# Quarter-row gather on 128 partitions, held weight loads and reordered evictions in a mixture-of-experts kernel

### What does this kernel compute?

```python
w = weights[conditions]                      # (32, 32, 32) out of (200, 32, 32)
xm = einsum('bct,bcd->bdt', x, w)            # the mixing; x is (32, 32, 256)
xf = xm.reshape(-1, 256)
scores = sigmoid(xf @ gate_w.T)              # 8 experts
_, sel = top_k(scores + expert_bias, 2)
for e in range(8):                           # rin = xf[token] * score
    h = silu(rin @ w1[e].T) * (rin @ w3[e].T)    # hidden 128
    out_sorted += m * (h @ w2[e].T)
routed = zeros.at[tok_idx].add(out_sorted)
shared = silu(xf @ sw1.T) * (xf @ sw3.T) @ sw2.T
return x + routed + shared
```

### Which lines change?

The gather takes quarter rows: the table is laid out so that row `s` of quarter `q` is at `q * 200 + s`, each of 128 partitions fetches one row of 256 elements (8 matrix rows, transposed in advance on the host), and GpSimd adds `(partition & 3) * 200` to the index. x is issued whole behind the index; the first weights, gate and bias are one transfer, issued once the gather is in. The warm-up has 13 matmuls instead of 30. ScalarE evicts the mixed tokens ahead of some weight casts. The first scale is loaded in two halves, ScalarE and VectorE trade output halves, and the last output bank is copied and stored in two pieces, the last one issued by ScalarE.

```diff
+QUARTERS = 4
+STATES = 200
+QROWS = CH // QUARTERS
+GATE_AT = WCOLS
+BIAS_AT = GATE_AT + KT * 8
+FIRST = BIAS_AT + 8
-WARM_UP = 30
+WARM_UP = 13
+FIRST_GROUP, SECOND_GROUP = slice(0, GT), slice(GT, TOKENS)
+LAST = (slice(GT, GT + GT // 2), slice(GT + GT // 2, TOKENS))
...
-        index_sb = sb("index_sb", [BATCH, 1], I32)
-        cond_rows = sb("cond_rows", [BATCH, CH, CH])
-        cond_turned = sb("cond_turned", [CH, CH, BATCH])
+        index_sb = sb("index_sb", [P, 1], I32)
+        quarter = sb("quarter", [P, 1], I32)
+        row_sb = sb("row_sb", [P, 1], I32)
+        cond_rows = sb("cond_rows", [P, QROWS * CH])
+        cond_turned = sb("cond_turned", [P, QROWS * CH])
+        first_in = sb("first_in", [P, FIRST])
...
-        turned = cond_turned[:].rearrange("c d (i j) -> c i d j", j=PER_TILE)
+        turned = cond_turned[:].rearrange("p (r i q) -> p i r q", r=QROWS, i=TILES)
+        def turned_block(g, j):
+            return turned[j * CH:(j + 1) * CH, g * GTILES:(g + 1) * GTILES]
         def diag_block(g, j):
-            return cond_diag[j * CH:(j + 1) * CH, g * GTILES:(g + 1) * GTILES, j * CH:(j + 1) * CH]
+            block = cond_diag[j * CH:(j + 1) * CH, g * GTILES:(g + 1) * GTILES, j * CH:(j + 1) * CH]
+            return block.rearrange("p i (r q) -> p i r q", q=QUARTERS)
...
             sp.dma_start(index_sb[:], index).then_inc(index_loaded, 16)
             sp.dma_start(x_in[:, 0:GTILES, :], x[:, 0:GTILES, :]).then_inc(x_loaded[0], 16)
-            sp.wait_ge(gather_started, 1)
             sp.dma_start(x_in[:, GTILES:TILES, :], x[:, GTILES:TILES, :]).then_inc(x_loaded[1], 16)
-            sp.dma_start(gate_in[:], gate).then_inc(gate_loaded, 16)
-            sp.dma_start(bias_sb[:], bias.partition_broadcast(P)).then_inc(gate_loaded, 16)
-            sp.dma_start(w_in[:, 0, :], weights[:, 0, :]).then_inc(shared_loaded, 16)
-            for e in (1, 1 + PAIRS):
+            sp.wait_ge(cond_gathered, 16)
+            sp.dma_start(first_in[:], first).then_inc(first_loaded, 16)
+            for e in (0, PAIRS):
                 sp.dma_start(w_in[:, e:e + PAIRS, :], weights[:, e:e + PAIRS, :]).then_inc(routed_loaded, 16)
...
+            leading, runner_up = expert_of(sp, 1), expert_of(sp, 2)
             sp.wait_ge(scale_written, 16)
-            load_scale(1, 0, first_scale_loaded)
-            load_scale(2, 1, scale_loaded)
+            for g, part in enumerate((FIRST_GROUP, SECOND_GROUP)):
+                load_scale(leading, 0, part, first_scale_loaded[g])
+            load_scale(runner_up, 1, slice(0, TOKENS), scale_loaded)
...
-            for g in range(GROUPS):
-                for m in range(KT):
-                    sp.wait_ge(result_ready[m], g + 1)
-                    sp.dma_start(out[:, m, g * GT:(g + 1) * GT],
-                                 result[:, m, g * GT:(g + 1) * GT]).then_inc(out_stored, 16)
+            for m, i, part in ((0, 1, FIRST_GROUP), (1, 1, FIRST_GROUP), (0, 2, SECOND_GROUP), (1, 2, LAST[0])):
+                sp.wait_ge(result_ready[m], i)
+                sp.dma_start(out[:, m, part], result[:, m, part]).then_inc(out_stored, 16)
...
         def _(pool):
+            pool.iota(quarter[:], pattern=[[0, 1]], base=0, channel_multiplier=1).then_inc(quarter_ready, 1)
             pool.wait_ge(index_loaded, 16)
+            pool.wait_ge(quarter_ready, 3)
+            pool.tensor_tensor(row_sb[:], index_sb[:], quarter[:], ALU.add).then_inc(row_ready, 1)
+            pool.wait_ge(row_ready, 1)
             pool.indirect_dma_start(
-                out=cond_rows[:].rearrange("b c d -> b (c d)"), out_offset=None,
-                in_=cond_w, in_offset=bass.IndirectOffsetOnAxis(ap=index_sb[:].bitcast(U32), axis=0),
-                engine_sem=gather_started,
+                out=cond_rows[:], out_offset=None,
+                in_=cond_w, in_offset=bass.IndirectOffsetOnAxis(ap=row_sb[:].bitcast(U32), axis=0),
             ).then_inc(cond_gathered, 16)
...
         def _(act):
-            act.copy(diag_block(0, 3), turned[:, 0:GTILES, :, 3]).then_inc(diag_ready[0], 1)
-            for j in (2, 3):
-                act.copy(diag_block(1, j), turned[:, GTILES:TILES, :, j]).then_inc(diag_ready[1], 1)
-            act.wait_ge(gate_loaded, 32)
+            for g in range(GROUPS):
+                for j in (2, 3):
+                    act.copy(diag_block(g, j), turned_block(g, j)).then_inc(diag_ready[g], 1)
+            def mixed_high(g, m):
+                act.wait_ge(mixed_ready, g * KT + m + 1)
+                act.copy(xt_hi[:, m, g * GT:(g + 1) * GT], out_ps[m][g][:]).then_inc(xt_hi_ready, 1)
+            mixed_high(0, 0)
+            act.wait_ge(first_loaded, 16)
             act.wait_ge(gate_zeroed, 1)
-            act.copy(gate_split[:, :, 0:EXPERTS], gate_in[:]).then_inc(gate_hi_ready, 1)
-            act.wait_ge(shared_loaded, 16)
-            w13_high(0, 0)
-            w2_high(0, 0)
-            for g in range(GROUPS):
-                for m in range(KT):
-                    act.wait_ge(mixed_ready, g * KT + m + 1)
-                    act.copy(xt_hi[:, m, g * GT:(g + 1) * GT], out_ps[m][g][:]).then_inc(xt_hi_ready, 1)
+            act.copy(gate_split[:, :, 0:EXPERTS], gate_in).then_inc(gate_hi_ready, 1)
+            mixed_high(0, 1)
+            w13_high_half(0, first_in, 0)
+            mixed_high(1, 0)
+            mixed_high(1, 1)
+            w13_high_half(0, first_in, 1)
+            w2_high(0, first_in)
...
-            for g in range(GROUPS):
-                act.wait_ge(summed, running * 8 + (2 * g + 1))
-                act.copy(result[:, 0, g * GT:(g + 1) * GT], out_ps[0][g][:]).then_inc(result_ready[0], 1)
+            act.wait_ge(summed, running * 8 + 2)
+            act.copy(result[:, 1, FIRST_GROUP], out_ps[1][0][:]).then_inc(result_ready[1], 1)
+            act.wait_ge(summed, running * 8 + 4)
+            for part in LAST:
+                act.copy(result[:, 1, part], out_ps[1][1][:, part.start - GT:part.stop - GT]).then_inc(result_ready[1], 1)
+            act.wait_ge(result_ready[1], 3)
+            act.dma_start(out[:, 1, LAST[1]], result[:, 1, LAST[1]]).then_inc(out_stored, 16)
...
         def _(dve):
             dve.memset(warm[:], 0.0).then_inc(warm_zeroed, 1)
+            dve.wait_ge(quarter_ready, 1)
+            dve.tensor_scalar(quarter[:], quarter[:], QUARTERS - 1, None, ALU.bitwise_and).then_inc(quarter_ready, 1)
+            dve.wait_ge(quarter_ready, 2)
+            dve.tensor_scalar(quarter[:], quarter[:], float(STATES), None, ALU.mult).then_inc(quarter_ready, 1)
             dve.memset(cond_diag[:], 0.0).then_inc(diag_zeroed, 1)
             dve.memset(gate_split[:].bitcast(F32), 0.0).then_inc(gate_zeroed, 1)
             dve.wait_ge(cond_gathered, 16)
-            dve.transpose(cond_turned[:], cond_rows[:].rearrange("b c d -> b d c")).then_inc(cond_turned_ready, 1)
+            dve.transpose(cond_turned[:], cond_rows[:]).then_inc(cond_turned_ready, 1)
...
-            for j in (0, 1, 2):
-                dve.tensor_copy(diag_block(0, j), turned[:, 0:GTILES, :, j]).then_inc(diag_ready[0], 1)
-            for j in (0, 1):
-                dve.tensor_copy(diag_block(1, j), turned[:, GTILES:TILES, :, j]).then_inc(diag_ready[1], 1)
+            for g in range(GROUPS):
+                for j in (0, 1):
+                    dve.tensor_copy(diag_block(g, j), turned_block(g, j)).then_inc(diag_ready[g], 1)
...
-            for g in range(GROUPS):
-                dve.wait_ge(summed, running * 8 + (2 * g + 2))
-                dve.tensor_copy(result[:, 1, g * GT:(g + 1) * GT], out_ps[1][g][:]).then_inc(result_ready[1], 1)
+            for g, part in enumerate((FIRST_GROUP, SECOND_GROUP)):
+                dve.wait_ge(summed, running * 8 + (2 * g + 1))
+                dve.tensor_copy(result[:, 0, part], out_ps[0][g][:]).then_inc(result_ready[0], 1)
```

More of the change, by code:

```diff
@@ L54, with adaln_ffn_kernel @@
 HBUFS = 4
-WARM_UP = 30
-def adaln_ffn_kernel(nc, x, index, cond_w, bias, gate, weights, residual, scratch, out):
+WARM_UP = 13
+FIRST_GROUP, SECOND_GROUP = slice(0, GT), slice(GT, TOKENS)
+LAST = (slice(GT, GT + GT // 2), slice(GT + GT // 2, TOKENS))
+def adaln_ffn_kernel(nc, x, index, cond_w, first, weights, residual, scratch, out):
     with ExitStack() as ctx:
@@ L70, in adaln_ffn_kernel @@
         x_in = sb("x_in", [P, TILES, DIM])
-        index_sb = sb("index_sb", [BATCH, 1], I32)
-        cond_rows = sb("cond_rows", [BATCH, CH, CH])
-        cond_turned = sb("cond_turned", [CH, CH, BATCH])
+        index_sb = sb("index_sb", [P, 1], I32)
[3 more added lines that the diff above has]
+        cond_turned = sb("cond_turned", [P, QROWS * CH])
         cond_diag = sb("cond_diag", [P, TILES, P])
-        gate_in = sb("gate_in", [P, KT, EXPERTS])
+        first_in = sb("first_in", [P, FIRST])
+        gate_in = first_in[:, GATE_AT:BIAS_AT].rearrange("p (k e) -> p k e", k=KT)
+        bias_sb = first_in[:, BIAS_AT:FIRST]
```

(106 more changed lines are left out.)

5 lines of the change are left out of this document (2 added, 3 removed).

### What did one profiled run look like?

One profiled execution on the slowest core, in us unless ns is written; L12 is line 12 of the kernel. 1 busy time (PEld: TensorE's weight loads), 2 busy tenths in 40 slices (PEclk: granted clock), 3 DMA queues, 4 the chain that ended last, 5 costly groups with the idle time before them and its releaser, 6 DMA issues.

```text
span 62.9 us, 905 instructions
## 1 busy us (share of the span) xinstructions
PE 57.1 (91%) x261; PEld 42.3 (67%) x261; DVE 40.4 (64%) x83; ACT 26.6 (42%) x53; POOL 15.8 (25%) x29
## 2 busy tenths in 40 slices
PE   2999995999999999999999999999999999999600
PEld 0334435997688575888887788887888888887200
DVE  3500498285059795945999999869397584886500
ACT  5400019966357248000881647137641265407300
POOL 1370000930000005300393066400940038400000
PEclk9999999999999999999999999999999999999998
DMA  0478799999980000388209740000000000000592
GB/s 0 115 258 289 138 412 414 430 414 446 396 360 16 0 8 13 94 245 211 117 16 274 195 193 0 0 0 0 10 5 0 0 0 10 0 0 0 224 361 82
DMA packets 2486, 9.03 MB, mean 144 GB/s; under 512 B 592, under 2 KB 656, under 8 KB 2096
## 3 DMA queue, kind: packets, MB, share of 16 engines
q1 hardware_dynamic: 2432, 8.83, 39.2%
q0 software_dynamic: 48, 0.13, 0.9%
HBM read 7.88 MB, written 1.08 MB: 142 GB/s over the span
## 4 chain that ended last, share of the span: by engine, by line
PE 78%; DMA 10%; DVE 5%; issue 1%
PE a_ps L576 23%; PE out_ps L599 22%; PE b_ps L576 22%; DMA cond_rows<-cond_w,index_sb 7%; PE out_ps L538 6%; DVE cond_turned L386 3%; DMA index_sb<-index 3%; PE a_ps L548 1%; PE b_ps L548 1%; DVE cond_diag L390 1%; DVE result L524 1%; PE out_ps L610 1%; PE out_ps L620 0%; PE out_ps L625 0%
## 5 line engine op out<-in xcount | busy, mean ns | idle before, releaser
L277 POOL TENSOR_TENSOR w_lo<-w_in,w_hi 128x256 fp32r<-128x256 f32 x12 | 9.7, 829 | 34.8 <-ACT w_hi L305 34.8
L318 ACT CAST hid_hi<-hidden 128x512 fp32r<-128x512 f32 x10 | 6.2, 621 | 10.3 <-DVE hidden L503 8.8
L530 PE MATMUL a_ps<-warm 128*128 128x512 bf16 x30 | 8.2, 442 | 1.2 <-DVE warm L382 1.2
L447 DVE TENSOR_TENSOR hid_lo<-hidden,hid_hi 128x512 fp32r<-128x512 f32 x10 | 7.9, 793 | 2.1 <-ACT hid_hi L318 2.1
L313 ACT ACTIVATE silu<-sa 128x512 f32<-128x512 f32 x8 | 5.1, 633 | 9.7 <-DVE sa L496 9.7
L496 DVE TENSOR_TENSOR sa<-a_ps,scale 128x512 f32<-128x512 f32 x8 | 5.5, 686 | 4.8 <-PE a_ps L576 3.2
L576 PE MATMUL a_ps<-xt_hi,w_hi 128*128 128x512 f32 x20 | 8.0, 398 | 0.1
L576 PE MATMUL b_ps<-xt_hi,w_hi 128*128 128x512 f32 x20 | 7.9, 397 | 0.0
L599 PE MATMUL out_ps<-hid_hi,w_hi 128*128 128x512 f32 x20 | 7.9, 396 | 0.0
L599 PE MATMUL out_ps<-hid_hi,w_lo 128*128 128x512 f32 x20 | 7.9, 396 | 0.0
L576 PE MATMUL b_ps<-xt_lo,w_hi 128*128 128x512 f32 x20 | 7.9, 395 | 0.0
(11 more groups left out here) (80 smaller groups left out, 74.6 us busy)
## 6 DMA issues: line engine op xcount, KB each, us to landing
w_in<-weights SPq DMA_DIRECT2D x2, 1536.0 KB, 8.7
scale<-scratch SPq DMA_DIRECT2D x4, 512.0 KB, 4.7
x_in<-x SPq DMA_DIRECT2D x2, 512.0 KB, 4.0
residual_sb<-residual SPq DMA_DIRECT2D x1, 1024.0 KB, 12.2
out<-result SPq DMA_DIRECT2D x4, 256.0 KB, 2.5
w_in<-weights SPq DMA_DIRECT2D x1, 384.0 KB, 4.1
scratch<-chosen_t SPq DMA_DIRECT2D x1, 32.0 KB, 1.8
index_sb<-index SPq DMA_DIRECT2D x1, 0.1 KB, 1.6
```

What stands on the lines that cost most here:

```text
L277: pool.tensor_tensor(w13_lo[slot][:, part], w_in[:, source, part], w13_hi[slot][:, part].bitcast(F32), ALU.subtract).then_inc(w13_lo_ready, 1)
L318: act.copy(hid_hi[k % HBUFS][:], hidden[k % 2][:]).then_inc(hid_hi_ready, 1)
L447: dve.tensor_tensor(hid_lo[k % HBUFS][:], hidden[k % 2][:], hid_hi[k % HBUFS][:].bitcast(F32), ALU.subtract).then_inc(hid_lo_ready, 1)
L530: pe.matmul(a_ps[0][:], warm[:, 0:P], warm[:], start=True, stop=True)
```

### How long did it take before?

| | |
|---|---|
| time before, median of 3 (lowest, highest) | 65.17 us (65.0, 65.25) |
| the profiled execution's own time | 64.68 us |
| its span | 62.9 us |
| busy: TensorE, VectorE, ScalarE, GpSimd | 57.1, 40.4, 26.6, 15.8 us |
| DMA | 9.03 MB, mean 144 GB/s |

### Did it help?

The edit saved 2.3% of the run time.

| | before | changed |
|---|---|---|
| median of 20 executions | 65.15 us | 64.33 us |
| lowest, highest | 64.88, 66.14 us | 63.39, 65.56 us |
| ratio to before, 95% interval | | 0.977 [0.974, 0.980] |
| profiled execution, its span | 64.68, 62.9 us | 63.90, 62.1 us |

The ratio leaves out ten executions of the changed kernel that ran at a mean granted clock of 0.97 and took 64.76 to 65.56 us, in the median 65.2, which is no gain; the other ten took 63.39 to 63.90. By the ratio the gain is 1.5 us (65.15 x 0.023).

A forecast was written before the change was run, and what follows sets the result against it. The prediction took TensorE to bound the kernel from 10.13 us to the last eviction at 59.20. Transpose, gather, held weights with bunched casts, and tail: 65.17 - 1.45 - 0.4 + 0.1 - 0.1 = 63.3 us, 8 times in 10 between 62.6 and 64.6.

The forecast's parts named there:

- The transpose gives 1.45 us: Ahead of the mixing: the transpose shrinks to 256 elements a partition, from 1.96 us to 0.5, a gain of 1.45 us.
- The copies into the diagonal stay at 1.0 us: Ahead of the mixing: copies into the block diagonal stay at 1.0 us; ScalarE's two for the first group take 0.83.
- The gather lands 0.4 us earlier: Ahead of the transpose: the gather starts 0.4 us later, competes with x alone, lands at about 6.7 us instead of 7.14.
- The held weights cost 0.1 us: During the mixing: held weights land by 10.9 us at worst, before it ends near 12.0; 0.1 us charged for bunched casts.
- The casts merely bunch up: Behind the held weights: the weight casts bunch up, for which 0.1 us is charged.
- The tail gains 0.1 us: After the last matmul: the last bank in halves trades 0.1 us of copying for a smaller last store, gaining 0.1 us.
- The clock could fall in the gap before the mixing: TensorE idles 2.5 us; at 1.2 GHz for the whole mixing 67.1 us, for 3.3 us 64.9; chance of slower 0.06.

### Why was the prediction nearly right, and where it was not?

The forecast was 63.3 us, in a range from 62.6 to 64.6; the measured ratio of 0.977 makes 63.65. **The main cause of the gain is the mixing's earlier start, 8.40 us instead of 10.13, through the transpose of 256 instead of 1,024 elements a partition**, while TensorE's work behind it kept its length (49.3 us against 49.0). The two transposes take 1.9 and 1.7 ns per element, so the count, and not the order in which the elements are read, makes nearly all of the difference. With the old gather and transpose put back the kernel took 65.52 us, against 63.99 with the new ones.

- *The transpose gives 1.45 us.* It gave 1.50 (1.96 to 0.46 us).
- *The copies into the diagonal stay at 1.0 us.* They took 0.84 (7.56 to 8.40): two copies on each engine, ScalarE's from the new layout 0.30 us each, where they lasted some 0.41 and VectorE's three were the path.
- *The gather lands 0.4 us earlier.* In the profiled pair it does not: 7.08 us against 7.14. It starts 0.7 us later than before, not 0.4 (3.35 against 2.62), as the index of 128 partitions needs 2.05 us instead of 1.59 to land, and the addition puts some 0.3 more behind it. The transfer is shorter, 3.5 to 4.1 us in five profiles with held weights, against 4.4 to 5.1 in three with 32 rows. One of these three, of the kernel before with 22 warm-up matmuls, has the old gather landing at 7.70 us instead of 7.14, so the size of this term stays open.
- *The held weights cost 0.1 us.* They cost nothing that is seen: first weights in 3.3 us, no gap of TensorE behind the mixing. The prediction gave the holding 0.1 us of cost and part of the gather's 0.4 us. Its larger worth is what it prevents: without it, with x issued whole and all weights behind it at once, the gather took 7.14 us, TensorE idled 4.0 us, its clock was at 0.50 for the next 3 us, and the kernel took 68.55 us. Waiting for the gather's issue alone, as the kernel before does, also prevents that: with the quarter rows on that kernel the gather took 3.0 us.
- *The casts merely bunch up.* The prediction gave the new order of evictions no part in the sum. It was needed: with the quarter rows alone on the kernel before, the mixing began at 7.74 us, but the kernel took 66.42 us, more than before, since ScalarE waited for weights ahead of the evictions. A low clock followed in the profile, but two executions at a mean clock of 0.992 and 1.000 lost as much. The new order of evictions added to that kernel made it 63.36. In the kernel before the weight casts ran at 10.61 us, during the mixing, and the old order left TensorE no gap; with the mixing 2.4 us earlier, the weights landed only at its end.
- *The tail gains 0.1 us.* **This is the step that failed**: it costs 0.9 us. With the old tail the kernel took 63.04 us instead of 63.99. Neither the second queue (63.90 with one queue) nor the pieces (62.98 with pieces and one queue, but the engines as before) do it. It is the swap of engines: VectorE is at its last subtraction when the first bank is ready, so the first store leaves 0.5 us later relative to the last matmul (0.69 us ahead of its end instead of 1.23), and 1 MB of stores at 360 GB/s is what the end waits for. The prediction looked at the last bank and its store and not at the first.
- *The clock could fall in the gap before the mixing.* The forecast took it to hold, and named 64.9 us should it fall for 3.3 us. It held at 1.00 in the profiled execution, after 2.8 idle us. But half of the changed kernel's executions had a mean granted clock of 0.97, and their median of 65.2 us is no less than the time before. An estimate: 0.97 over a span of 63.4 us is 3.8 us at 0.50. All 17 executions of the four kernels with the held loads and 22 warm-up matmuls had 0.98 or more. That the gap caused the low clocks is likely, but no profile of such an execution was read. The mechanism is seen elsewhere: in two other kernels' profiles the granted clock is 0.50, 1.2 GHz, for about 3 us, once at the end of a gap of 4.0 us and once 1.4 us after a gap of 1.62 us. The Trainium skill, "TensorE: Matmul & The Clock Gate", section "Part 1: The HAM clock gate", names two states of the clock gate, 1.2 GHz for an idle engine and 2.4 GHz for a busy one. The fall in the gap of 4.0 us agrees; the other came while the engine was at work again.

What the forecast missed cancels in part: the tail is 1.0 us worse than said, and the rest is better than said by 0.6. Without the miss in the tail the time would have been about 62.7 us, at the lower edge of the range, so that the forecast came this close is in part luck. The part of the front that is neither gather nor tail was not isolated: 65.52 us with the old gather, less the 0.9 of the tail, would be about 64.6, so some 0.6 us may belong to the order of loads and evictions together. The first scale in two halves was not tested by itself.

### What carries over to other kernels?

When a stage is moved earlier, look at what stands in program order behind it: a wait that cost nothing before (casts for weights that had long landed) can now come last and take the whole gain and more. A small transfer on its own queue still shares the DMA engines with everything queued, so what is needed first should have little beside it. A shorter warm-up that leaves TensorE idle before its first real work risks the lower clock: here half of the executions took 1.5 us more, which 22 warm-up matmuls instead of 13, with at most 1.1 us idle before the mixing, appear to avoid. Where the final stores are as long as the end itself, give the first bank to the engine that is free at that moment; the last piece matters less.

### What did the hardware show that was not expected?

- TensorE's clock fell behind a gap of only 1.62 us in one profile (0.50 from 14.6 to 18.0 us) and held behind one of 2.8 us in another. The fall did not come at the gap but 1.4 us after the work had resumed, so that the gap caused it is not shown.
- The granted clock also falls in the idle end of the span, where it costs nothing: to 0.94 and then 0.50 in the last microsecond of the kernel before. A mean a little under 1 is by itself no sign of a slower stretch of work.
- The length of the slow warm-up differs from execution to execution. The timelines of the weight loads show the matmuls 0.43 us apart until 4.5 us in the kernel before, and until 6.3 us in the changed one with 22 of them and the old tail, so the 22 took 7.50 us there and ran until the mixing. In both the granted clock reads 1.00 all the while: for the first microseconds that column is no evidence.

The former, then the latter:

```profile
4.16 0.15 PEld L530 LDWEIGHTS a_ps<-warm 128*128 128x128 bf16 x1 [0.27 <-issue]
4.51 4.42 PEld L530 LDWEIGHTS a_ps<-warm 128*128 128x128 bf16 x21 [0.20 <-issue]
```

```profile
5.87 0.15 PEld L567 LDWEIGHTS a_ps<-warm 128*128 128x128 bf16 x1 [0.28 <-issue]
6.30 1.90 PEld L567 LDWEIGHTS a_ps<-warm 128*128 128x128 bf16 x9 [0.27 <-issue]
```

- The gather's issue on GpSimd hardly grew with four times the rows: 1.12 us for 128 rows of 1 KB, 0.99 for 32 rows of 4 KB.
